# Graph attention on one core: masks of two source slices as 16-bit halves of one PSUM bank, and four shared banks for TensorE in place of two

## The chip, the cores and the metric

One core of one Trainium2 chip runs the whole program. The metric is device time in microseconds (us), the median of the runs of one kernel on one chip.

## The reference

For each of 16 graphs of 512 nodes with 384 features and a boolean 512x512 adjacency, four layers follow each other. Each is `x = x + layer(relu(layernorm(x)), adj)`. Layers 0, 2 and 3 are graph attention (GAT) with 12 heads of 32 features; layer 1 is ordinary masked attention with 6 heads of 64.

```python
h = einsum('bnd,ade->bane', feat_in, W)
th = tanh(h)
attn = leaky_relu(th @ w_src + swap(th @ w_dst), 0.2)
attn = softmax(where(adj, attn, -999.0), axis=-1)
feat_out = elu(heads_joined(einsum('banm,bame->bane', attn, h) + b))
gate = sigmoid(feat_in @ H_w.T + H_b)
return gate * feat_out + (1.0 - gate) * feat_in
```

## The kernel before

Everything is float32. The stages run one after the other: GAT over 16 graphs (layer 0), masked attention over 16 graphs (layer 1), GAT over 32 graphs (layers 2 and 3). One *period* of a GAT stage handles one graph `i` in its attention part, while the projections of graph `i+1` and the transposes of graph `i+2` are made between the attention's pieces. Loops carry two periods per turn.

The attention of a graph is six *visits* (`attend`, three groups of four heads, two halves of the source nodes each, a half being two slices of 128 nodes). For a visit VectorE makes eight tiles `wts` (`weights`, L1031: the larger of a row `vb` and a column scalar `ucol`, times the mask of that slice, read from PSUM). TensorE then multiplies them, 16 times L502 and 16 times L505 (each instruction pair of a float32 matmul counted), into `acc` (bank 4) and `den` (bank 5). VectorE can be two visits ahead: `wts` has two buffers.

Between the visits TensorE works through `RING`, 20 tasks written out by hand. Each fills one PSUM bank, which ScalarE empties in the same order (`empty`, `empty_back`):

- before visit 1: `den` (transposes of the denominators, L527), `H0` (a projection, six matmuls, L472), `bk0`, `bk1`, `bk2` (transposes of the previous graph's `acc`, L527; four each)
- before visit 2: `H1`, `H2`, `H3` (L472), `HT0`, `HT1`, `HT2` (transposes of `hb`, L478, four each; the last of each reads what `H3` left)
- before visit 3: `D` (scores, L482), whose maximum VectorE takes (`dmax`, L1011) ahead of the weights of visit 4
- before visit 4: `Z0` (L472), `C` (transposes of the score rows, L487), `Z1` (L472)
- before visit 5: `Z2`; after it: `Z3`, `T0`, `T1`, `T2` (transposes of the normalized graph, L466)

Task number `pos` uses bank `ring[pos % 2]`, banks 6 and 7. `free_bank` makes TensorE wait until ScalarE has emptied the bank's last task, which is the task before the last one. `HT0` also waits ahead of its fourth transpose for `H3` to be emptied.

PSUM has eight banks. Four hold the masks as float32, one for each slice of 128 source nodes; ScalarE writes them with `convert_mask` (L768), two instructions for each half, from bytes `maskb` that SyncE's queue loads from `adj_t`, the transposed adjacency, at 512 bytes a row. The masked attention of layer 1 uses the same banks for other things and reads its own masks from `maskb` on GpSimd.

The queues that matter: SyncE's queue carries, in each period, the load of `vb` for the next graph, a mask load, the store of the result and the load of `x`. Ahead of the first period it carries two mask loads, then `hbias`, `zbias` and a load of `x`. GpSimd does the elementwise work on results (`scale_o`, `result`, `skip_product`, `skip_sum`, `add_h`, `values`, `bias_z`).

```python
def bank_of(pos):
    return ring[pos % 2]
mask, acc, den, ring = banks[0:4], banks[4], banks[5], banks[6:8]
```

Of the kernel before, what the change touches and what calls it, by code (L numbers as in the profile page):

```python
# [4 lines left out]

F32 = mybir.dt.float32
F32R = mybir.dt.float32r
U8 = mybir.dt.uint8
ALU = mybir.AluOpType
ACT = mybir.ActivationFunctionType  # L10
# [53 lines left out]
def program(nc, x, adj, adj_t, gat_w, gat_wsd, gat_bias, wq, wk, wv, wf, mha_bias, mha_bf, out):  # L64
    ctx = ExitStack()
    with ctx:
        def sb(name, shape, dt=F32):
            return ctx.enter_context(nc.sbuf_tensor(name, shape, dt))
# [33 lines left out]

        rows = sb("rows", [P, N])
        vrow = sb("vrow", [P, N])
        maskb = sb("maskb", [P, 2, NT, N], U8)
        wcat = sb("wcat", [P, KC, 2 * D])
        wsd = sb("wsd", [P, KC, 32])
        hbias = sb("hbias", [P, D])
# [29 lines left out]
        probs = hn[:, 1, :, :].rearrange("p t d -> p (t d)").rearrange("p (r n) -> p r n", r=3)  # L138

        banks = [ctx.enter_context(nc.psum_tensor(f"bank{i}", [P, 512], F32))[:, :] for i in range(8)]  # L140
        mask, acc, den, ring = banks[0:4], banks[4], banks[5], banks[6:8]
        s_ps, pt_ps, ctx_ps, mring, out_ps = banks[0:2], banks[2:4], banks[4], banks[5:7], banks[7]

        vd = nc.dram_tensor("vd", [2, H, N], F32).ap()
# [122 lines left out]
            drain(end - 1, 1)  # L267

        def bank_of(pos):
            return ring[pos % 2]  # L270

        def mha_units(eng, pre, at, drain):
            pre(0, 0)
# [16 lines left out]
        def _(sp):  # L290
            sp.sem_inc(stored, 1)

            def load_mask(s, src):
                sp.dma_start(maskb[:, s], src.rearrange("(t p) n -> p t n", p=P)).then_inc(mask_in[s], 16)

            def gat(first, layers, off):
                src = x if first == 0 else out
# [44 lines left out]
                def period(i, s, prev, nxt, k2, k3):  # L342

                    late_v(i, s)
                    if k2 is not None:
                        sp.wait_ge(mask_ready, 2 * i + 2)
                        met(sp)
                        load_mask(s, adj_t[k2])
                    if nxt:
                        v_to_dram(i + 1, 1 - s)  # L350
                        early_v(i + 1, 1 - s)
                    if prev is not None:
                        store(i - 1, prev)
                    if k3 is not None:
                        load_x(i + 1, 1 - s, k3)

                if first:
                    sp.wait_ge(m_negm_ready, B)
                load_mask(0, adj_t[0])
                load_mask(1, adj_t[1])  # L360
                hbias_load(1 if first else 0)
                zbias_load(1 if first else 0)
                load_x(first, 0, 2)
# [68 lines left out]
        def _(pe):  # L432
# [3 lines left out]

            def free_bank(i, pos, prev):

                p = pos - 2
                while p >= 0 and not prev and RING[p] in BACK:  # L440
                    p -= 2
                if p < 0:
                    p += NR
                    if not (isinstance(i, int) and i < 0):
                        pe.wait_ge(task_free, (i + 1) * NTASK + TASK[RING[p]] + 1)
                    else:
                        pe.wait_ge(task_free, TASK[RING[p]] + 1)
                elif RING[p] in BACK:
                    pe.wait_ge(back_free, (i - 1) * NBACK + BACK[RING[p]] + 1)
                else:  # L450
                    g = i + 2 if RING[p][0] == "T" else i + 1
                    pe.wait_ge(task_free, g * NTASK + TASK[RING[p]] + 1)

            def task(i, s, key, prev, first=False):

                kind, n = key
                pos = RING.index(key)
                bank = bank_of(pos)
                g = i + 2 if kind == "T" else i + 1
                if not first or n == 2:  # L460
                    free_bank(i, pos, prev)
                if kind == "T":
                    if n == 0:
                        pe.wait_ge(hn_ready, g + 1)
                    for t in range(NT):
                        last = nc.tensor.transpose(bank[:, t * P:(t + 1) * P], hn[:, s, t, n * P:(n + 1) * P], ident[:, :])  # L466
                elif kind in "HZ":
                    cols = slice(0, D) if kind == "H" else slice(D, 2 * D)
                    if key == ("H", 0):
                        pe.wait_ge(task_free, g * NTASK + TASK["T", 2] + 1)  # L470
                    for c in range(KC):
                        last = nc.tensor.matmul(bank[:, 0:D], hnT[:, c, n * P:(n + 1) * P], wcat[:, c, cols],  # L472
                                                start=c == 0, stop=c == KC - 1)
                elif kind == "HT":
                    for t in range(NT):
                        if t == NT - 1 and n == 0:
                            pe.wait_ge(task_free, g * NTASK + TASK["H", 3] + 1)
                        last = nc.tensor.transpose(bank[:, t * P:(t + 1) * P], hb[:, t, n * P:(n + 1) * P], ident[:, :])  # L478
                elif kind == "D":
                    pe.wait_ge(task_free, g * NTASK + TASK["HT", 2] + 1)  # L480
                    for c in range(KC):
                        last = nc.tensor.matmul(bank[32 * c:32 * c + 32, :], wsd[:, c, :], thT[:, c, :],  # L482
                                                start=True, stop=True, tile_position=(0, 32 * c))
                else:
                    pe.wait_ge(task_free, g * NTASK + TASK["D", 0] + 1)
                    for t in range(NT):
                        last = nc.tensor.transpose(bank[:, t * P:(t + 1) * P], rows[:, t * P:(t + 1) * P], ident[:, :])  # L487
                last.then_inc(task_done, 1)
# [21 lines left out]
            def turn_back(i, s, key, prev=True, drained=False):  # L510

                kind, n = key
                pos = RING.index(key)
                bank = bank_of(pos)
                if drained:
                    if pos >= 2 and pos != 3:
                        pe.wait_ge(back_free, (i - 1) * NBACK + BACK[RING[pos - 2]] + 1)
                else:
                    free_bank(i, pos, prev)
                if kind == "den":  # L520
                    pe.wait_ge(den_free, i)
                    src = denT[:, :]
                else:
                    pe.wait_ge(acc_free, (i - 1) * GROUPS + n + 1)
                    src = accT[:, n, :]
                for t in range(NT):
                    last = nc.tensor.transpose(bank[:, t * P:(t + 1) * P], src[:, t * P:(t + 1) * P], ident[:, :])  # L527
                last.then_inc(back_done, 1)
# [167 lines left out]
        def _(act):  # L696
# [65 lines left out]
            def convert_mask(i, s, half_of, seen):  # L762

                if half_of == 0:
                    act.wait_ge(mask_in[s], seen)
                at_least(act, wts_ready, i * VISITS - 1 + half_of)
                for t in (2 * half_of, 2 * half_of + 1):
                    last = nc.scalar.activation(mask[t][:, :], maskb[:, s, t, :], ACT.Copy)  # L768
                last.then_inc(mask_ready, 1)

            def copy_acc(i, g):
                act.wait_ge(visit_done, i * VISITS + 2 * g + 2)
# [195 lines left out]
        def _(dve):  # L968
# [49 lines left out]
            def weights(i, s, v):  # L1018
                g, half_of = v // 2, v % 2
                if half_of == 0:  # L1020
                    dve.wait_ge(v_in[g], 16 * i + 16)
                if g == 0:
                    dve.wait_ge(mask_ready, 2 * i + 1 + half_of)
                if v == 0:
                    dve.wait_ge(task_free, i * NTASK + TASK["C", 0] + 1)
                if not (isinstance(i, int) and i == 0 and v < 2):
                    dve.wait_ge(visit_done, i * VISITS + v - 1)
                for tt in range(2):
                    t = 2 * half_of + tt
                    for q in range(Q):  # L1030
                        last = nc.vector.scalar_tensor_tensor(out=wts[:, v % 2, tt, q, :], in0=vb[:, Q * g + q, :],  # L1031
                                                              scalar=ucol[:, s, t, Q * g + q:Q * g + q + 1], in1=mask[t][:, :],
                                                              op0=ALU.max, op1=ALU.mult)
                last.then_inc(wts_ready, 1)

# [163 lines left out]
        def _(pool):  # L1199
# [105 lines left out]
            def mha(before):  # L1305
# [4 lines left out]
                def mask(i, s):  # L1310
                    pool.wait_ge(mask_in[s], 8 * (i + before - s) + 16)
                    met(pool)
                    nc.gpsimd.tensor_scalar(negm[:, s, :, :], maskb[:, s, :, :], -1.0, -NEG, ALU.add, ALU.mult).then_inc(m_negm_ready, 1)

                def scale(i, u):
                    r = u % 3
# [35 lines left out]
def layout(inputs):  # L1352
# [5 lines left out]

    gat = ("L0_gnn_", "L2_gnn_", "L3_gnn_")
    adj = a("adj")  # L1360
    wsd = np.zeros((len(gat), P, KC, 32), np.float32)
    for l, g in enumerate(gat):
        for h in range(H):
# [3 lines left out]
    return {  # L1367
        "x": np.ascontiguousarray(a("x")),
        "adj": np.ascontiguousarray(adj),
        "adj_t": np.ascontiguousarray(adj.transpose(0, 2, 1)),  # L1370

        "gat_w": np.stack([np.concatenate([a(g + "W").transpose(1, 0, 2).reshape(D, D), a(g + "H_w").T], 1) for g in gat]),
        "gat_wsd": wsd,
# [21 lines left out]
```

## Time and profile before

| what | value |
|---|---|
| median of 3 runs | 3441.64 us (3441.02 to 3446.97) |
| the profiled execution | 3441.07 us, its span 3439.3 us |
| TensorE matmul busy | 3237.9 us, 94% of the span |
| VectorE busy | 2631.8 us, 77% |
| ScalarE busy | 1773.6 us, 52% |
| GpSimd busy | 1686.9 us, 49% |
| mean granted TensorE clock | 0.986 |

The time is the span and 1.8 us around it. A busy share is over the whole program, which has stages of different kinds: the first GAT stage ends near 774 us, the second begins near 1907 us and lasts to the end. Matmuls overlap in the pipeline, and their ends are modelled, so the distance between the starts of instructions tells more than their durations.

### The profile page before, as it was taken

The page shows a single profiled execution, that of the slowest core. Times are in us where ns is not written, and L with a number is a line of the kernel's source. Part 1 is how long each engine was busy: PE and PEld are TensorE (multiplying, and loading weights), DVE is VectorE, ACT ScalarE, POOL GpSimd, SP SyncE. Part 2 cuts the span into 40 slices and gives each one's busy share as a digit, 9 for nine tenths or more (in the row PEclk, how much of TensorE's full clock was granted, in tenths as well). Part 3 has the DMA queues.
Part 4 walks back from the last instruction along what each step waited for, and adds up shares of the span by engine and source line. Part 5 has one row for each costly group of instructions (what it writes and reads, how often), then busy time and mean ns, then how long its engine had stood idle before and what let it go on. Part 6 is the DMA issues. An engine that isn't in the chain of part 4 may idle for free.

```text
span 3439.3 us, 56766 instructions
## 1 busy us (share of the span) xinstructions
PE 3237.9 (94%) x18528; PEld 1535.6 (45%) x18528; DVE 2631.8 (77%) x5099; ACT 1773.6 (52%) x3249; POOL 1686.9 (49%) x924
## 2 busy tenths in 40 slices
PE   6999999986999999999999799999999999999996
PEld 3444444433555555555555344444443444444442
DVE  4888888874667667766666388888888888888886
ACT  3445445434666666656665344454454445545542
POOL 3556556652333333333333245656555565655565
PEclk9999999998999999999999899999999999999998
DMA  2233333212000100110010323332233333223331
GB/s 106 95 117 116 116 116 116 99 61 85 32 32 33 60 31 31 40 53 31 31 49 19 102 108 117 116 115 89 97 107 134 120 117 114 89 96 109 117 105 65
DMA packets 136247, 291.31 MB, mean 85 GB/s; under 512 B 7008, under 2 KB 115936, under 8 KB 117664
## 3 DMA queue, kind: packets, MB, share of 16 engines
q1 hardware_dynamic: 130096, 280.11, 23.6%
q10 hardware_dynamic: 6000, 9.54, 0.8%
q8 instruction: 52, 0.85, 0.1%
q14 instruction: 99, 0.81, 0.1%
HBM read 238.11 MB, written 51.51 MB: 84 GB/s over the span
## 4 chain that ended last, share of the span: by engine, by line
PE 69%; ACT 3%; issue 2%; DVE 1%; DMA 0%; POOL 0%; POOLq 0%; DVEq 0%; SPq 0%; ACTq 0%
PE bank L472 16%; PE bank L502 10%; PE bank L505 10%; PE bank L604 7%; PE bank L637 5%; PE bank L616 5%; PE bank L625 4%; PE bank L647 4%; PE bank L597 4%; PE bank L527 2%; PE bank L466 1%; PE bank L478 1%; ACT hb L723 1%; ACT zb L727 1%; PE bank L482 1%
## 5 line engine op out<-in xcount | busy, mean ns | idle before, releaser
L1031 DVE SCALAR_TENSOR_TENSOR wts<-vb,ucol,bank 128x512 f32<-128x512 f32 x2304 | 1532.5, 738 | 107.4 <-PE bank L505 84.9
L472 PE MATMUL bank<-wcat,hnT 128*128 128x384 f32 x2304 | 820.0, 500 | 10.0 <-ACT hnT L719 1.6
L502 PE MATMUL bank<-wts,negm 128*32 128x512 f32 x4608 | 681.9, 604 | 28.5 <-DVE wts L1031 20.1
L505 PE MATMUL bank<-wts,negm 128*3 128x512 f32 x4608 | 672.8, 596 | 0.0
L472 PEld LDWEIGHTS bank<-wcat,hnT 128*128 128x128 f32 x2304 | 417.1, 191 | 418.5 <-issue 128.9
L1321 POOL TENSOR_SCALAR hn<-ex,rinv 128x512 f32<-128x512 f32 x384 | 265.3, 692 | 666.2 <-DVE rinv L1133 408.0
L1141 DVE COPY wts<-bank 128x512 f32<-128x512 f32 x384 | 260.3, 678 | 171.9 <-PE bank L625 171.5
L913 ACT ACTIVATE ex<-o,nmax 128x512 f32<-128x512 f32 x384 | 275.8, 718 | 154.0 <-DVE nmax L1125 135.1
L1239 POOL TENSOR_TENSOR gate<-zb,zbias 128x1536 f32<-128x1536 f32 x48 | 167.8, 3496 | 353.3 <-ACT zb L727 353.3
L1125 DVE CUSTOM_DVE_ANT_0 o<-bank,negm 128x512 f32<-128x512 f32 x384 | 263.5, 686 | 62.1 <-PE bank L616 43.0
L505 PEld LDWEIGHTS bank<-wts,negm 128*3 128x3 f32 x4608 | 132.5, 86 | 364.5 <-issue 364.5
L616 PE MATMUL bank<-k_parts,q_parts 128*128 128x512 f32 x768 | 274.8, 439 | 15.2 <-DVE nmax L1125 12.2
L1245 POOL TENSOR_TENSOR o<-o,rcp 128x1536 f32<-128x1536 f32 x48 | 133.4, 2780 | 313.6 <-ACT o L759 313.6
L502 PEld LDWEIGHTS bank<-wts,negm 128*32 128x32 f32 x4608 | 137.7, 110 | 319.5 <-issue 286.4
L1262 POOL TENSOR_TENSOR res<-ex,skip 128x1536 f32<-128x1536 f32 x48 | 166.3, 3464 | 212.6 <-DVE ex L1047 212.6
L604 PE MATMUL bank<-hnT,wcat 128*128 128x512 f32 x576 | 262.9, 592 | 1.2 <-ACT hnT L883 1.2
L727 ACT ACTIVATE zb<-bank 128x384 f32<-128x384 f32 x192 | 94.2, 491 | 299.0 <-PE bank L472 299.0
L625 PEld LDWEIGHTS bank<-ident,hn 128*128 128x128 f32 x1536 | 189.8, 141 | 110.1 <-issue 76.4
L625 PE MATMUL bank<-ident,hn 128*128 128x128 f32 x1536 | 231.1, 273 | 3.9 <-DVE wts L1141 1.9
L723 ACT ACTIVATE hb<-bank 128x384 f32<-128x384 f32 x192 | 93.3, 486 | 217.5 <-PE bank L472 217.5
L1011 DVE TENSOR_REDUCE dm<-bank 96x1 f32<-96x512 f32 x48 | 33.0, 688 | 221.1 <-PE bank L482 221.1
L637 PE MATMUL bank<-wts,skip 128*64 128x512 f32 x768 | 175.4, 598 | 0.8 <-DVE wts L1141 0.8
(97 smaller groups left out, 4411.9 us busy)
## 6 DMA issues: line engine op xcount, KB each, us to landing
vb<-vd SPq DMA_DIRECT2D x144, 1024.0 KB, 8.2
out<-res SPq DMA_DIRECT2D x64, 768.0 KB, 9.6
xin<-out SPq DMA_DIRECT2D x44, 768.0 KB, 7.9
maskb<-adj_t SPq DMA_DIRECT2D x48, 256.0 KB, 6.0
res<-out SPq DMA_DIRECT2D x16, 768.0 KB, 4.7
xin<-x SPq DMA_DIRECT2D x14, 768.0 KB, 7.9
maskb<-adj SPq DMA_DIRECT2D x16, 256.0 KB, 6.4
xin<-out ACTq DMA_DIRECT2D x4, 768.0 KB, 6.3
```

The lines of the kernel that those rows point to most:

```text
L472: last = nc.tensor.matmul(bank[:, 0:D], hnT[:, c, n * P:(n + 1) * P], wcat[:, c, cols], start=c == 0, stop=c == KC - 1)
L502: nc.tensor.matmul(acc[32 * q:32 * q + 32, :], vals[:, s, t, Q * g + q, :], wts[:, v % 2, tt, q, :], start=t == 0, stop=t == NT - 1, tile_ ...
L505: last = nc.tensor.matmul(den[32 * q:32 * q + GROUPS, :], dden[:, s, t, Q * g + q, 2 - g:5 - g], wts[:, v % 2, tt, q, :], start=g == 0 and ...
L604: last = nc.tensor.matmul(bank[:, :], w[:, k, c * P:(c + 1) * P], hnT[:, k, :], start=k == 0, stop=k == KC - 1)
L616: last = nc.tensor.matmul(s_ps[u % 2][:, :], q_parts[:, h, t * P:(t + 1) * P], k_parts[:, part, h, :], start=part == 0, stop=part == 1)
L625: last = nc.tensor.transpose(pt_ps[u % 2][:, k * P:(k + 1) * P], probs[:, u % 3, k * P:(k + 1) * P], ident[:, :])
L637: last = nc.tensor.matmul(ctx_ps[64 * a:64 * a + 64, :], mv_tile[:, s, k, h * MD:(h + 1) * MD], probT[:, (s + q) % 2, a, k, :], start=k == ...
L913: nc.scalar.activation(expd[:, r, :], scores[:, r, :], ACT.Exp, bias=nmax[:, r:r + 1], scale=-1.0, accum_out=rsum[:, r:r + 1]).then_inc(m_ ...
L1031: last = nc.vector.scalar_tensor_tensor(out=wts[:, v % 2, tt, q, :], in0=vb[:, Q * g + q, :], scalar=ucol[:, s, t, Q * g + q:Q * g + q + 1 ...
L1125: nc.vector.tensor_tensor_reduce(out=scores[:, r, :], in0=s_ps[u % 2][:, :], in1=negm[:, s, u % NT, :], scale=-1.0, scalar=3e38, op0=ALU.a ...
L1141: nc.vector.tensor_copy(probT[:, (s + q) % 2, h % 2, :, t * P:(t + 1) * P], pt_ps[u % 2].rearrange("p (k n) -> p k n", k=NT)).then_inc(m_p ...
L1321: nc.gpsimd.tensor_scalar(probs[:, r, :], expd[:, r, :], rinv[:, r:r + 1], 1.0, ALU.mult, ALU.mult).then_inc(m_prob_ready, 1)
```

## The change

Two masks share a PSUM bank. The host lays `adj_t` out so that a 32-bit word holds the mask of one source slice in its low 16 bits and that of the other slice of the half in its high 16 bits. ScalarE copies such words as int32, one instruction for each half of the sources in place of two, and VectorE reads a mask as every second 16-bit element of the bank. That leaves four banks for `RING`. A mask load carries 4096 bytes for each partition in place of 2048. The waits follow: a task waits for the one four before it, and `HT0` waits for `H2` ahead of its first transpose, since the bank no longer implies it, and for `H3` ahead of its fourth as before. Layer 1 reads its masks through a view of the same tile and is otherwise as it was.

```diff
-        maskb = sb("maskb", [P, 2, NT, N], U8)
+        maskb = sb("maskb", [P, 2, 2, N, 4], U8)
...
-        mask, acc, den, ring = banks[0:4], banks[4], banks[5], banks[6:8]
+        mask, acc, den, ring = banks[0:2], banks[4], banks[5], (banks[2], banks[3], banks[6], banks[7])
+        mask_words = [m.bitcast(I32) for m in mask]
+        mask_of = [m.bitcast(U16).rearrange("p (n k) -> p k n", k=2) for m in mask]
...
         def bank_of(pos):
-            return ring[pos % 2]
+            return ring[pos % len(ring)]
...
+            def load_mask_words(s, src):
+                sp.dma_start(maskb[:, s], src).then_inc(mask_in[s], 16)
...
-                p = pos - 2
+                p = pos - len(ring)
                 while p >= 0 and not prev and RING[p] in BACK:
-                    p -= 2
+                    p -= len(ring)
...
-                if not first or n == 2:
+                if not first:
                     free_bank(i, pos, prev)
...
-                        if t == NT - 1 and n == 0:
-                            pe.wait_ge(task_free, g * NTASK + TASK["H", 3] + 1)
+                        if t % 3 == 0 and n == 0:
+                            pe.wait_ge(task_free, g * NTASK + TASK["H", 3 if t else 2] + 1)
...
-                    if pos >= 2 and pos != 3:
-                        pe.wait_ge(back_free, (i - 1) * NBACK + BACK[RING[pos - 2]] + 1)
+                    if pos >= len(ring):
+                        pe.wait_ge(back_free, (i - 1) * NBACK + BACK[RING[pos - len(ring)]] + 1)
...
-                for t in (2 * half_of, 2 * half_of + 1):
-                    last = nc.scalar.activation(mask[t][:, :], maskb[:, s, t, :], ACT.Copy)
-                last.then_inc(mask_ready, 1)
+                nc.scalar.activation(mask_words[half_of], maskb[:, s, half_of, :, :].rearrange("p n b -> p (n b)").bitcast(I32),
+                                     ACT.Copy).then_inc(mask_ready, 1)
...
-                                                              scalar=ucol[:, s, t, Q * g + q:Q * g + q + 1], in1=mask[t][:, :],
+                                                              scalar=ucol[:, s, t, Q * g + q:Q * g + q + 1], in1=mask_of[half_of][:, tt, :],
                                                               op0=ALU.max, op1=ALU.mult)
...
+    adj_t = np.zeros((B, P, 2, N, 4), np.uint8)
+    adj_t[..., 0::2] = adj.transpose(0, 2, 1).reshape(B, 2, 2, P, N).transpose(0, 3, 1, 4, 2)
```

## Rows read from the trace of the kernel before

**Rows 1.** The page: busy time of the engines, and TensorE's in 40 slices.

```profile
PE 3237.9 (94%) x18528; PEld 1535.6 (45%) x18528; DVE 2631.8 (77%) x5099; ACT 1773.6 (52%) x3249; POOL 1686.9 (49%) x924
...
PE   6999999986999999999999799999999999999996
```

**Rows 2.** Busy time by stretch (PE, PEld, DVE, ACT, POOL; clock; DMA share; GB/s).

```profile
417.67:463.40 45.73, 44.72 (x290) 19.00 (x291) 38.93 (x66) 22.50 (x39) 27.20 (x11) 1.00 0.31 109
463.40:509.33 45.93, 44.87 (x291) 18.98 (x291) 39.38 (x66) 23.00 (x41) 27.65 (x11) 1.00 0.32 109
2800.00:3300.00 500.00, 488.50 (x3160) 207.56 (x3162) 428.25 (x712) 246.69 (x426) 298.05 (x109) 1.00 0.32 110
```

**Rows 3.** Timeline from 401 to 438 us: TensorE's tasks, start and duration in us.

```profile
401.35 0.60 PE L487 MATMUL bank<-ident,rows 128*128 128x128 f32 x4
...
402.10 2.20 PE L472 MATMUL bank<-wcat,hnT 128*128 128x384 f32 x6
...
404.23 1.06 PE L502 MATMUL bank<-wts,negm 128*32 128x512 f32 x8
...
413.50 2.20 PE L472 MATMUL bank<-wcat,hnT 128*128 128x384 f32 x6
...
415.54 1.94 PE L466 MATMUL bank<-ident,hn 128*128 128x128 f32 x12
...
416.28 0.96 PEld L466 LDWEIGHTS bank<-ident,hn 128*128 128x128 f32 x8 [0.38 <-ACT zb L727]
...
421.24 0.66 PE L527 MATMUL bank<-ident,denT 128*128 128x128 f32 x4
...
421.73 2.10 PE L472 MATMUL bank<-wcat,hnT 128*128 128x384 f32 x6
...
423.67 0.60 PE L527 MATMUL bank<-ident,accT 128*128 128x128 f32 x4
...
424.49 1.20 PE L527 MATMUL bank<-ident,accT 128*128 128x128 f32 x8 [0.22 <-ACT hb L723]
...
425.61 1.07 PE L502 MATMUL bank<-wts,negm 128*32 128x512 f32 x8
...
435.09 0.49 PE L478 MATMUL bank<-ident,hb 128*128 128x128 f32 x3
...
435.84 0.77 PE L478 MATMUL bank<-ident,hb 128*128 128x128 f32 x5 [0.25 <-ACT hb L723]
...
436.86 0.66 PE L478 MATMUL bank<-ident,hb 128*128 128x128 f32 x4 [0.25 <-ACT thT L729]
...
437.44 1.06 PE L502 MATMUL bank<-wts,negm 128*32 128x512 f32 x8
```

**Rows 4.** Timeline of TensorE alone, the last task and first visit of a plain period.

```profile
2595.80 1.94 PE L466 MATMUL bank<-ident,hn 128*128 128x128 f32 x12
2597.68 1.06 PE L502 MATMUL bank<-wts,negm 128*32 128x512 f32 x8
```

**Rows 5.** The same timeline as rows 3: VectorE and ScalarE.

```profile
404.72 1.11 ACT L768 ACTIVATE bank<-maskb 128x512 f32<-128x512 uint8 x2
...
429.32 5.36 DVE L1031 SCALAR_TENSOR_TENSOR wts<-vb,ucol,bank 128x512 f32<-128x512 f32 x8 [1.47 <-PE bank L505]
...
436.20 1.08 ACT L729 ACTIVATE thT<-bank 128x512 f32<-128x512 f32 x2 [0.42 <-PE bank L478]
...
441.99 0.69 DVE L1011 TENSOR_REDUCE dm<-bank 96x1 f32<-96x512 f32 x1 [3.85 <-PE bank L482]
...
443.18 7.32 DVE L1031 SCALAR_TENSOR_TENSOR wts<-vb,ucol,bank 128x512 f32<-128x512 f32 x11
```

**Rows 6.** The page: the mask loads (KB each, us from issue to landing).

```profile
maskb<-adj_t SPq DMA_DIRECT2D x48, 256.0 KB, 6.0
```

**Rows 7.** Timeline: a wait at the start, and the one at the change of layers.

```profile
11.36 0.51 POOL L1268 TENSOR_SCALAR hbias<-hbias 128x384 f32<-128x384 f32 x1 [7.56 <-DMA zbias<-gat_bias]
...
2647.82 1.94 PE L502 MATMUL bank<-wts,negm 128*32 128x512 f32 x8 [4.41 <-DMA wsd<-gat_wsd]
```

More of the change, by code:

```diff
@@ L7 @@
 F32R = mybir.dt.float32r
+I32 = mybir.dt.int32
+U16 = mybir.dt.uint16
 U8 = mybir.dt.uint8
@@ L140, in program @@
         banks = [ctx.enter_context(nc.psum_tensor(f"bank{i}", [P, 512], F32))[:, :] for i in range(8)]
-        mask, acc, den, ring = banks[0:4], banks[4], banks[5], banks[6:8]
+        mask, acc, den, ring = banks[0:2], banks[4], banks[5], (banks[2], banks[3], banks[6], banks[7])
+        mask_words = [m.bitcast(I32) for m in mask]
+        mask_of = [m.bitcast(U16).rearrange("p (n k) -> p k n", k=2) for m in mask]
+        adj_bytes = maskb[:, :, :, :, :].rearrange("p s h n b -> p s (h n b)")[:, :, 0:NT * N].rearrange("p s (t n) -> p s t n", t=NT)
         s_ps, pt_ps, ctx_ps, mring, out_ps = banks[0:2], banks[2:4], banks[4], banks[5:7], banks[7]
@@ L293, in load_mask @@
             def load_mask(s, src):
-                sp.dma_start(maskb[:, s], src.rearrange("(t p) n -> p t n", p=P)).then_inc(mask_in[s], 16)
+                sp.dma_start(adj_bytes[:, s], src.rearrange("(t p) n -> p t n", p=P)).then_inc(mask_in[s], 16)
+            def load_mask_words(s, src):
+                sp.dma_start(maskb[:, s], src).then_inc(mask_in[s], 16)
             def gat(first, layers, off):
@@ L347, in period @@
                         met(sp)
-                        load_mask(s, adj_t[k2])
+                        load_mask_words(s, adj_t[k2])
                     if nxt:
@@ L358, in gat @@
                     sp.wait_ge(m_negm_ready, B)
-                load_mask(0, adj_t[0])
-                load_mask(1, adj_t[1])
+                load_mask_words(0, adj_t[0])
+                load_mask_words(1, adj_t[1])
                 hbias_load(1 if first else 0)
@@ L437, in free_bank @@
             def free_bank(i, pos, prev):
-                p = pos - 2
+                p = pos - len(ring)
                 while p >= 0 and not prev and RING[p] in BACK:
-                    p -= 2
+                    p -= len(ring)
+                if p >= 0 and RING[p] in BACK:
+                    pe.wait_ge(back_free, (i - 1) * NBACK + BACK[RING[p]] + 1)
+                    return
+                of = i + 1
                 if p < 0:
                     p += NR
[L444 to L451, printed above, removed]
+                    of = i
+                g = of + 1 if RING[p][0] == "T" else of
+                if not (isinstance(g, int) and g < 0):
                     pe.wait_ge(task_free, g * NTASK + TASK[RING[p]] + 1)
@@ L1312, in mask @@
                     met(pool)
-                    nc.gpsimd.tensor_scalar(negm[:, s, :, :], maskb[:, s, :, :], -1.0, -NEG, ALU.add, ALU.mult).then_inc(m_negm_ready, 1)
+                    nc.gpsimd.tensor_scalar(negm[:, s, :, :], adj_bytes[:, s, :, :], -1.0, -NEG, ALU.add, ALU.mult).then_inc(m_negm_ready, 1)
                 def scale(i, u):
@@ L1369, in layout @@
         "adj": np.ascontiguousarray(adj),
-        "adj_t": np.ascontiguousarray(adj.transpose(0, 2, 1)),
+        "adj_t": adj_t,
         "gat_w": np.stack([np.concatenate([a(g + "W").transpose(1, 0, 2).reshape(D, D), a(g + "H_w").T], 1) for g in gat]),
```

## The prediction

> **What bounds the kernel now.** I read the page first: TensorE is busy in 94% of the span and in nine tenths or more of nearly every slice [rows 1]. Then the busy time by stretch. In a GAT period TensorE is busy 44.72 of 45.73 us at a clock of 1.00, VectorE 38.93, ScalarE 22.50, and DMA takes a third [rows 2]. So a GAT period is TensorE's, and VectorE is the only engine near it. Last the timeline, where I read starts rather than durations. The reader should look for pieces of equal work that take unequal time.
>
> A transpose costs 0.11 us in a row without waits: four last 0.60 or 0.66 and three 0.49 [rows 3]. The step from a last transpose into a visit costs 0.09 more: `HT2` takes 0.58 from its start to the visit (436.86 to 437.44), `den` 0.49 to the projection behind it (421.24 to 421.73), and both begin after a pause. A projection takes 1.94 behind transposes without a pause (421.73 to 423.67) and 2.04 after a visit or a pause (413.50 to 415.54). Against this, `bk` takes 1.94, `HT` 2.35, `C` 0.75, `Z1` 2.13 and `T` 1.88 [rows 3, 4]. The brackets name who releases them, ScalarE's copy of `hb`, `thT` or `zb`: the task two places ahead, that is, a bank. One of them is no bank: `HT0`'s fourth transpose (435.84) waits for `H3`, which it reads.
>
> **Four banks in place of two, by task.** In all of them the task four places back has been emptied long before.
>
> - `bk0` to `bk2`: now 423.67 to 425.61, 1.94. Twelve transposes at 0.11 and the step of 0.09 make 1.40. Saved 0.54. `bk2` now waits for `den`, which is emptied while `H0` runs. It happens in the 44 periods that have both a graph before and one after.
> - `HT`: 2.35 now. The pause before the fourth transpose stays, and so does the 0.05 that the restart behind it costs. The pause before `HT2` goes: `HT2` starts 1.02 after 435.84, where five transposes and that restart need 0.60, so 0.42, and its own restart of 0.05 goes with it. Saved 0.47, in 46 periods.
> - `C` and `Z1`: `C` takes 0.75 where 0.44 do, 0.31 saved; `Z1` then starts without a pause and sheds 0.10. 0.41, in 46 periods.
> - `T`: 1.88 against 1.40, 0.47 (in most periods; 43 count, as the one at the change of layers, below, gains nothing).
>
> Sum: 44 x 0.54 = 23.8, 46 x 0.47 = 21.6, 46 x 0.41 = 18.9, 43 x 0.47 = 20.2, together 84.5 us. A period of 45.73 becomes 43.84.
>
> **The turn of the loop.** Fifteen of the periods last 0.20 to 0.25 longer, always at the loop's turn, as 45.93 against 45.73 [rows 2]; the extra lies between `T2` and the visit. I read it as TensorE's instruction stream coming late because it stood at `T2`'s wait a microsecond earlier. Without that wait it can run ahead. Bounds 0 and 15 x 0.21; I take 3.1.
>
> **Masks on ScalarE.** One instruction in place of two for each half: 1.11 for two now [rows 5], so about 0.6 each saved if a 32-bit copy costs what the 8-bit one does. It is hidden by TensorE in a period. Nothing shows a copy of int32; at double the price it would be where it was.
>
> **Masks on VectorE.** `wts` costs 5.36 us for eight, 0.67 each [rows 5]. Reading every second 16-bit element of PSUM is in no row. Below: nothing, one element per step as now. Above: each element takes two steps; of the 0.67 some 0.53 would then come twice, if the fixed part is as in other rows, so +0.53 each. I take nothing. Cover: the weights of visit 4 start at 443.18 and end at 448.54. Visit 4 is due at 450.21: 404.23 lies 13.44 ahead of the visit at 417.67, of which 0.25 is a long `T` (2.13 against 1.88), and the next visit 0 comes at 463.40. So 1.67 are spare, 1.26 after `C` and `Z1` shrink, or 0.16 for each of eight. Visit 5 leaves 1.6 over sixteen, 0.10 each. In all, 43.84 less 38.93 over 48 is 0.10 as well. Up to +0.10 us an instruction nothing happens. As `D` itself comes 1.01 earlier in the period, VectorE's idle 3.85 before it shrinks to about 2.8 [rows 5].
>
> **Behind the shorter waits.** ScalarE empties `bk0` to `bk2` at about 0.57 to 0.60 each (two `thT` in 1.08 [rows 5]) while TensorE fills one in 0.44. So `bk2` is emptied only about 0.25 earlier, and `scale_o`, `exps` and `finish` move by that. `finish` is followed by the 2.8 above, so nothing on the path waits.
>
> **Loads.** A mask load doubles to 512 KB; now 256 KB land in 6.0 us [rows 6]. It is issued a period and more before its use, so it is hidden within the stages. At the start it is not: `zbias` stands behind two mask loads on SyncE's queue, and GpSimd's first work waits for it until 11.36 [rows 7]. Half a megabyte more could cost 0 to 2 us; I take 1. At the change of layers the visit at 2647.82 waits for weights [rows 7], whose load was issued once the projections were done; a shorter `T` ahead of it is handed back, hence 43.
>
> **Prologues and ends.** Each stage's first tasks lose the pauses of `T2` and `HT2` and two mask copies: some 1.2 each, 2.4. The last period of each stage is VectorE's; 0.3 each.
>
> Sum: 84.5 + 3.1 + 2.4 + 0.6 - 1.0 = 89.6. From the profiled 3441.07 this gives 3351.5; the median of the runs is 0.6 above that execution, so 3352.
>
> **Weighed against the skill.** By the idle that the brackets show, a period could save 0.22 at `bk` and 0.25 at `HT2`, while `T` and `C` show none [rows 3]; 46 x 0.47 = 22 and thus 3419. The Trainium skill (Perfetto Trace Analysis, Identifying the Most-Contended Engine) calls matmul busy time a poor measure of the distance to the roof, because matmuls are pipelined. The trace agrees, by a `T` that shows no idle and takes 1.88 where 1.40 would do; by that rule the start distances count, and the sum is the 84.5 above.
>
> **The rivals.**
>
> - *VectorE becomes the bound*, the other side. Place: `wts`, by slower reads of half words. Decides from about +0.10 an instruction; the whole gain is lost near +0.13 (45.73 less 38.93 over 48 is 0.14). At +0.53 a period is 38.93 + 25.4 + 0.5, 64.8, and 48 of them add 19.1 each: 4360. At +0.2: 49.0, 3600. For it: no such read in the trace. Against: ScalarE's bytes to float32 take what float32 takes.
> - *The long pauses go and the restarts stay*: each transposes' task still waits a little, as ScalarE is slower than TensorE there (0.57 against 0.44). Then `bk` saves 0.38, `C` 0.31, `HT` 0.41, `T` 0.31: 62 to 64 us, with nothing from the turn 3378.
> - *Only the shown idle comes back*: 3419.
> - *No change*: TensorE waits for data, not for banks. The pauses before `bk1`, `HT2` and `T1` speak against it, as what they read had been ready. The Trainium skill (TensorE: Matmul & The Clock Gate, HAM oscillation) tells of a kernel where PSUM double buffering gave no further gain; by that example this one would stay at 3441. Rows 3 show pauses here that name ScalarE's copies.
>
> **How the numbers follow.** Forecast 0.72, its own range 3345 to 3365 (turn of the loop 0 to 3, start 0 to 2, a tenth of the sum). Restarts stay 0.12. Shown idle only 0.04. No change 0.03. VectorE slower 0.07. The last 0.02 is for less than 3345. Range 3344 to 3385, which holds the forecast and most of the restarts. A measurement tells about 0.2% (7 us) from no change. Faster: 0.72 + 0.12 + 0.04 + 0.02 = 0.90; same 0.03; slower 0.07.
>
> **What would show it.** In a period without a turn: visit 0 to visit 0 in 43.84; `bk` and `T` 1.40 to the next visit, `HT` 1.87, `C` 0.44, `Z1` 2.03; one pause left, before `HT0`'s fourth transpose; `wts` at 0.67; L768 once a half at about 0.6; VectorE's idle before L1011 about 2.8. It is wrong if `wts` lasts over 0.77, if a bracket at L502 names VectorE, or if twelve transposes still take over 1.5.

## The result and the profile after

The changed kernel takes 3355.5 us (median of 4 runs, 3353.7 to 3357.5) against 3443.5 before (4 runs). The ratio is 0.9742, with a 95% interval from 0.9727 to 0.9756. The forecast was 3352, in a range from 3344 to 3385. The execution profiled below lasted 3357.3 us with a span of 3355.2.

The page after, engine by engine, answers to [rows 1]:

```profile
PE 3188.9 (95%) x18528; PEld 1543.0 (46%) x18528; DVE 2625.4 (78%) x5099; ACT 1698.9 (51%) x3153; POOL 1688.2 (50%) x924
...
PE   6999999976999999999999799999999999999996
```

TensorE runs the same 18528 matmuls and yet is "busy" for 49 us less. Those microseconds were pauses that the page had counted as work: the busy share rose from 94 to 95% while 84 us went. The Trainium skill (Perfetto Trace Analysis, Identifying the Most-Contended Engine) warns of this measure. The trace agrees: a period showed 1.01 us of idle and gave up 1.89.

Busy time of two GAT periods in a row, the second with the turn of a loop at its end, answers to [rows 2]:

```profile
404.47:448.31 43.84, 43.59 (x292) 19.05 (x291) 39.05 (x66) 21.19 (x38) 27.49 (x11) 1.00 0.34 121
448.31:492.15 43.84, 43.59 (x292) 19.05 (x291) 39.10 (x66) 21.20 (x38) 27.48 (x11) 1.00 0.34 120
```

Both take 43.84, the number forecast, where 45.73 and 45.93 stood. TensorE's idle in a period fell from 1.01 to 0.25. The timeline of the first, TensorE's tasks, answers to [rows 3, 4]:

```profile
408.53 2.10 PE L480 MATMUL bank<-wcat,hnT 128*128 128x384 f32 x6
...
410.47 1.47 PE L535 MATMUL bank<-ident,accT 128*128 128x128 f32 x12
...
411.87 1.07 PE L510 MATMUL bank<-wts,negm 128*32 128x512 f32 x8
...
421.35 0.49 PE L486 MATMUL bank<-ident,hb 128*128 128x128 f32 x3
...
422.10 1.20 PE L486 MATMUL bank<-ident,hb 128*128 128x128 f32 x9 [0.25 <-ACT hb L731]
...
423.23 1.07 PE L510 MATMUL bank<-wts,negm 128*32 128x512 f32 x8
...
433.12 0.60 PE L495 MATMUL bank<-ident,rows 128*128 128x128 f32 x4
...
433.56 2.10 PE L480 MATMUL bank<-wcat,hnT 128*128 128x384 f32 x6
...
435.59 1.07 PE L510 MATMUL bank<-wts,negm 128*32 128x512 f32 x8
...
446.91 1.47 PE L474 MATMUL bank<-ident,hn 128*128 128x128 f32 x12
...
448.31 1.06 PE L510 MATMUL bank<-wts,negm 128*32 128x512 f32 x8
```

`bk` now goes from 410.47 to 411.87, 1.40; `HT` from 421.35 to 423.23, 1.88; `C` from 433.12 to 433.56, 0.44; `Z1` to 435.59, 2.03; `T` from 446.91 to 448.31, 1.40. One bracket is left, before `HT0`'s fourth transpose, and it names ScalarE's copy of what `H3` made.

VectorE and ScalarE in the same period, and the mask loads on the page (KB each, us to landing), answer to [rows 5, 6]:

```profile
415.58 5.35 DVE L1038 SCALAR_TENSOR_TENSOR wts<-vb,ucol,bank 128x512 f32<-128x512 f32 x8 [0.75 <-PE bank L513]
...
427.78 0.69 DVE L1018 TENSOR_REDUCE dm<-bank 96x1 f32<-96x512 f32 x1 [3.38 <-PE bank L490]
...
436.09 0.60 ACT L775 ACTIVATE bank<-maskb 128x512 int32<-128x512 int32 x1
```

```profile
L1038 DVE SCALAR_TENSOR_TENSOR wts<-vb,ucol,bank 128x512 f32<-128x512 f32 x2304 | 1528.4, 737 | 62.0 <-PE bank L513 43.9
...
maskb<-adj_t SPq DMA_DIRECT2D x48, 512.0 KB, 7.3
```

Eight weights take 5.35 as before: every second 16-bit element of PSUM is read at the speed of float32. A copy of int32 takes 0.60, as one of bytes did. A load of twice the size lands 1.3 us later, far ahead of its use.

### The profile page after: what moved, and what is told of

Read it like the earlier page. It is cut to its first block, busy times and chain, and to the rows that moved or that the text cites. A ratio compares the mean times of both kernels' runs of the same rounds, so it can differ in the third digit from the quotient of the medians.

```text
span 3355.2 us, 56623 instructions
## 1 busy us (share of the span) xinstructions
PE 3188.9 (95%) x18528; PEld 1543.0 (46%) x18528; DVE 2625.4 (78%) x5099; ACT 1698.9 (51%) x3153; POOL 1688.2 (50%) x924
## 4 chain that ended last, share of the span: by engine, by line
PE 71%; issue 2%; DVE 2%; ACT 1%; DMA 0%; POOL 0%; POOLq 0%; DVEq 0%; SPq 0%; ACTq 0%
PE bank L480 15%; PE bank L510 10%; PE bank L513 10%; PE bank L612 7%; PE bank L624 5%; PE bank L645 5%; PE bank L633 4%; PE bank L605 4%; PE bank L655 4%; PE bank L535 2%; PE bank L474 1%; PE bank L486 1%; PE bank L490 1%; DVE wts L1038 1%; ACT hb L731 0%
```

## The experiments

Each is an edit of the changed kernel. A "period" is from one visit 0 of TensorE to the next, in full periods without a turn of the loop.

### The masks alone

```diff
-        mask, acc, den, ring = banks[0:2], banks[4], banks[5], (banks[2], banks[3], banks[6], banks[7])
+        mask, acc, den, ring = banks[0:2], banks[4], banks[5], banks[6:8]
...
-                p = pos - len(ring)
+                p = pos - 2
```

with the other waits of `free_bank`, `task` and `turn_back` as they were before.

> The masks of the change (16-bit halves, one ScalarE copy for each half, 512 KB loads), but two shared banks and the waits of the kernel before. Theory (the gain is the waits for banks): 3441 as before, within 4 us; a plain GAT period 45.73, with bk 1.94, HT 2.35, C 0.75, T 1.88 as before. Rival (the gain comes from the lighter ScalarE or the other load): part or all of the 88 us appear, a period below 45.6.

Measured: 3439.3 us (10 runs), ratio to before 0.9985 (0.9976 to 0.9995). The period is 45.73, and its timeline has the old pauses:

```profile
424.73 0.60 PE L536 MATMUL bank<-ident,accT 128*128 128x128 f32 x4
425.55 1.19 PE L536 MATMUL bank<-ident,accT 128*128 128x128 f32 x8 [0.22 <-ACT hb L732]
...
436.90 0.77 PE L487 MATMUL bank<-ident,hb 128*128 128x128 f32 x5 [0.25 <-ACT hb L732]
437.92 0.65 PE L487 MATMUL bank<-ident,hb 128*128 128x128 f32 x4 [0.25 <-ACT thT L738]
...
462.59 1.95 PE L475 MATMUL bank<-ident,hn 128*128 128x128 f32 x12
```

The layout of the masks buys the 0.15% between the medians (0.05 to 0.24), and nothing in a period. All else is the banks and their waits.

### Doubled mask copies

```diff
+                nc.scalar.activation(pad[:, half_of, :], maskb[:, s, half_of, :, :].rearrange("p n b -> p (n b)").bitcast(I32), ACT.Copy)
                 nc.scalar.activation(mask_words[half_of], maskb[:, s, half_of, :, :].rearrange("p n b -> p (n b)").bitcast(I32),
```

> The changed kernel with the mask copies of ScalarE doubled, the second of each going to an unused tile, so that ScalarE has as many instructions as before. Theory (the saved copies are hidden by TensorE): a plain period 43.84, the whole within 3 us of the changed kernel, the prologues up to 1.2 us longer each. Rival (ScalarE's lighter load is a part of the gain): a period above 43.9.

Measured: 3352.6 us (4 runs), ratio 0.9727 (0.9712 to 0.9742), period 43.84. ScalarE's lighter load is worth nothing that can be measured, as forecast: TensorE hides it.

### Three banks

```diff
-        mask, acc, den, ring = banks[0:2], banks[4], banks[5], (banks[2], banks[3], banks[6], banks[7])
+        mask, acc, den, ring = banks[0:2], banks[4], banks[5], (banks[2], banks[6], banks[7])
```

with the wait taken from the last task on the same bank.

> The changed kernel with three shared banks in place of four (bank 3 unused). Theory (a task only has to skip over two tasks whose banks are still full): three are enough, since the task three places back is emptied in time everywhere; a plain period 43.84 and 3355 in all, T2 at most 0.05 late behind Z3. Rival (each bank more gives more): a period between 44 and 45.5, some 3365 to 3420.

Measured: 3350.1 us (4 runs), ratio 0.9731 (0.9715 to 0.9748). The plain period is 43.84. The third bank brings the whole gain of a plain period, and the fourth nothing more there. At the 15 turns of a loop, though, `T` takes 1.53 to 1.65, so 0.13 to 0.25 more and 2.3 us in all, where the expectation allowed 0.05. The whole time is not longer for it, as this profile's beginnings of the stages are shorter (the first visit comes at 48.94). The timeline of one such `T` and of a plain one:

```profile
399.76 1.47 PE L474 MATMUL bank<-ident,hn 128*128 128x128 f32 x12
401.30 0.64 PE L510 MATMUL bank<-wts,negm 128*32 128x512 f32 x4
...
443.74 1.47 PE L474 MATMUL bank<-ident,hn 128*128 128x128 f32 x12
445.14 0.64 PE L510 MATMUL bank<-wts,negm 128*32 128x512 f32 x4
```

The twelve transposes last 1.47 in both, so `T2` starts without a pause; but the visit comes after 1.54 in the first and after 1.40 in the second. Here `T2` waits for `Z3`, whose bank comes free just in time: in the second, ScalarE is done with it at 444.43 (below), and the third group of four transposes is due at 444.62 (443.74 and eight times 0.11).

```profile
443.94 0.49 ACT L735 ACTIVATE zb<-bank 128x384 f32<-128x384 f32 x1 [1.02 <-PE bank L480]
```

### The waits of T, and of bk

```diff
+            def two_before(i, pos, key):
+                if key in (('T', 1), ('T', 2)):
+                    of = RING[pos - 2]
...
+                        pe.wait_ge(task_free, (i + 2 if of[0] == "T" else i + 1) * NTASK + TASK[of] + 1)
```

called behind `free_bank`; in the three other kernels the tuple holds `T1` alone, `T2` alone, and `bk1` and `bk2`.

> The changed kernel, in which T1 and T2 wait in addition for the task two places before, as they did with two banks. Theory (terms add up, and the longer period at the loop's turn comes from T2's wait): T back at 1.88, a plain period 44.31, and 0.20 to 0.25 more in some of the loop's turns, so 43 x 0.47 + 3.1 = 23 us over the changed kernel, 3379. Rival for the turn (it is a matter of the whole stream or of alignment): 3375 to 3376, no period longer than the plain one.

> The changed kernel, in which T1 alone waits in addition for Z3, two places before. Theory (a turn of the loop is late where TensorE's stream has stood at a wait shortly before it, and eight transposes, 0.88 us, after T1's wait leave it more room than the four after T2's): T 1.75 to 1.79 in a plain period (a pause of 0.31 and restarts of 0.05), and less than 0.10 more at the turns. Rival (any pause in T brings the turn's 0.20 to 0.25): the full extra in about 15 periods.

> The changed kernel, in which T2 alone waits in addition for T0, two places before. Theory: a pause ahead of T2 of some 0.30, T 1.70 to 1.80 in a plain period, and 0.20 to 0.25 more in about 15 of the loop's turns. Rival (the turn's extra belongs to T1's wait or to both together): no extra at the turns.

> The changed kernel, in which bk1 and bk2 wait in addition for the task two places before. Theory: bk back at 1.94 and nothing else, a plain period 44.38, 44 x 0.54 = 23.8 over the changed kernel, 3379, and no longer periods at the loop's turns, as this wait lies far from the turn. Rival (a pause there is taken up by a later one): less than 15 us more.

| waits added | time, us (runs) | plain period | T (bk) | late at the turns |
|---|---|---|---|---|
| none (the changed kernel) | 3355.5 (4) | 43.84 | 1.40 | 0 of 15 |
| T1, T2 | 3376.3 (4) | 44.31 | 1.87 | 15 of 15, 3.8 us in all |
| T1 | 3368.8 (1) | 44.20 | 1.77 | 0 of 15 |
| T2 | 3375.9 (1) | 44.31 | 1.87 | 15 of 15, 3.2 us in all |
| bk1, bk2 | 3375.6 (1) | 44.38 | 1.40 (bk 1.94) | 0 of 15 |

The loops have 15 turns in all, and "late" counts those whose `T` lasts more than 0.03 us over a plain one; the kernel before has 15, and 3.5 us in all. The three kernels with a wait in `T` also have five periods ahead of the loops whose `T` is 0.06 to 0.14 longer. No turn lies there. A `T` of the kernel with both waits, plain and at a turn:

```profile
361.30 1.94 PE L483 MATMUL bank<-ident,hn 128*128 128x128 f32 x12
363.18 0.64 PE L519 MATMUL bank<-wts,negm 128*32 128x512 f32 x4
...
405.61 1.94 PE L483 MATMUL bank<-ident,hn 128*128 128x128 f32 x12
407.74 0.64 PE L519 MATMUL bank<-wts,negm 128*32 128x512 f32 x4 [0.19 <-issue]
```

and of the kernel with `T2`'s wait alone:

```profile
318.41 1.04 PE L483 MATMUL bank<-ident,hn 128*128 128x128 f32 x8
319.69 0.66 PE L483 MATMUL bank<-ident,hn 128*128 128x128 f32 x4 [0.25 <-ACT hnT L737]
320.50 1.07 PE L519 MATMUL bank<-wts,negm 128*32 128x512 f32 x8
```

The kernel with `T1`'s wait alone, at a turn, where it takes 1.76:

```profile
406.43 1.84 PE L483 MATMUL bank<-ident,hn 128*128 128x128 f32 x12
408.19 1.07 PE L519 MATMUL bank<-wts,negm 128*32 128x512 f32 x8
```

Three things follow. Terms of different tasks add up: `T`'s waits give 0.47 a period and `bk`'s 0.54. The banks' part of `HT` (0.47) and `C` with `Z1` (0.41) have no run of their own; they are read from the two timelines, and together they are what is left of the 1.89. Within `T` the terms do not add up, and there the expectation for `T2` alone (1.70 to 1.80) missed: `T` is 1.87 with that wait alone too, since `T2` is released when `T0` is emptied, at a time that `T1`'s pause does not move. And the late turns come with `T2`'s wait: `T1`'s alone makes none late. So the theory for both waits held, though its 3379 was 3 us too high, and the time that came is the one that the rival without late turns had given. The run with three banks adds that no pause is needed: a wait that is met only just in time, 0.44 us of transposes before the turn, is enough. That fits a stream of instructions which passes the wait late and then has too little work queued to cover the loop's turn; the queue itself is in no row, so this last step is argued.

### One and two more weights for each visit

```diff
+                for n in range(1):
+                    nc.vector.scalar_tensor_tensor(out=pad[:, v % 2, n, :], in0=vb[:, Q * g, :],
+                                                   scalar=ucol[:, s, 2 * half_of, Q * g:Q * g + 1], in1=mask_of[half_of][:, 0, :],
+                                                   op0=ALU.max, op1=ALU.mult)
```

and `range(2)` in the other.

> The changed kernel with one more weights instruction of VectorE for each visit, nine for eight, as if each cost 0.08 us more. Theory (1.26 us are spare ahead of visit 4, 1.6 ahead of visit 5, and 4.9 in a period): a plain period stays at 43.84; the prologues and the last periods, which wait for VectorE, add some 6 us, 3357 to 3364. Rival (VectorE is already the bound next door, and some wait of its own uses up the spare time): a period of 44.2 and more, 3375 upwards.

> The changed kernel with two more weights instructions of VectorE for each visit, ten for eight, as if each cost 0.17 us more. Theory (VectorE is then the bound): its work in a period is 38.9 + 12 x 0.67 = 47.0, and with its waits a period takes 47.0 to 47.8, so 48 x 3.2 to 3.9 over the changed kernel, 3510 to 3550, slower than the kernel before. Rival (the visits hide more of it): a period under 46.5, below 3490.

Measured: 3360.2 us (2 runs), period 43.84, with one more; 3519.6 us (2 runs), ratio 1.0212 (1.0179 to 1.0245), with two more. Busy time of a period of either (TensorE first, VectorE third):

```profile
403.00:446.84 43.84, 43.59 (x292) 19.03 (x291) 42.82 (x72) 21.30 (x38) 27.48 (x11) 1.00 0.36 123
```

```profile
430.01:477.11 47.10, 43.78 (x291) 19.02 (x290) 46.67 (x78) 21.15 (x38) 27.44 (x11) 1.00 0.33 109
```

The first has VectorE busy in 98% of a period that is not a hundredth longer. In the second, visits wait for VectorE:

```profile
463.60 1.07 PE L511 MATMUL bank<-wts,negm 128*32 128x512 f32 x8 [1.97 <-DVE wts L1043]
...
470.10 1.07 PE L511 MATMUL bank<-wts,negm 128*32 128x512 f32 x8 [0.73 <-DVE wts L1043]
```

So the cover forecast for a dearer read, up to about 0.10 us an instruction, holds at 0.08 and is gone at 0.16 (46.67 less 39.05 over 48, where 0.17 had been put), and the rival's price is real; its condition was not met.

### The changed kernel once more

> The changed kernel once more. Theory (its executions differ by how long TensorE stays at the lower clock at the stages' beginnings): every plain period 43.84 again, and the span differs from the first profile's 3355.2 by the time of visit 0 of the first period and of the attention's first tasks alone; 3350 to 3358. Rival (the 3.5 us over the forecast lie in the periods): periods that differ between the profiles.

Measured: 3353.6 us (4 runs), ratio 0.9734 (0.9719 to 0.9749), period 43.84 throughout. Its span is 4.3 us shorter than the first profile's. The largest difference, 4.05, lies in the prologue of the second GAT stage, from the first transpose to visit 0: 36.07 us in the first profile, 32.02 in this one. That is not where the expectation had put it: visit 0 of the first period comes 1.5 us earlier (52.05), but the attention stage is no shorter, 1128.8 against 1128.1, and its first projections are slower rather than faster. Busy time and clock (the last column but two) of the 45 us there, first profile and this one:

```profile
1890.00:1935.00 45.00, 28.48 (x98) 16.56 (x102) 9.84 (x24) 16.88 (x33) 12.54 (x8) 0.73 0.33 127
```

```profile
1886.00:1931.00 45.00, 25.79 (x106) 15.02 (x110) 11.94 (x32) 16.88 (x33) 12.56 (x8) 0.81 0.39 142
```

### HT in another order, and TensorE kept busy

```diff
+                    if n == 0:
+                        pe.wait_ge(task_free, g * NTASK + TASK["H", 2] + 1)
+                    for t in range(NT - 1):
+                        nc.tensor.transpose(bank[:, t * P:(t + 1) * P], hb[:, t, n * P:(n + 1) * P], ident[:, :])
+                    if n < 2:
+                        return
+                    pe.wait_ge(task_free, g * NTASK + TASK["H", 3] + 1)
+                    for m in range(KC):
+                        nc.tensor.transpose(bank_of(RING.index(("HT", m)))[:, (NT - 1) * P:NT * P], hb[:, NT - 1, m * P:(m + 1) * P],
+                                            ident[:, :]).then_inc(task_done, 1)
```

> The changed kernel with the transposes of HT in another order: the first three of HT0, HT1 and HT2, then the fourth of each, which reads what H3 left. It needs three banks at once. Theory (the pause left in a period, 0.42 and a restart of 0.05, is the wait for H3's copy, which nine transposes of 0.11 cover): HT 1.40, a plain period 43.37, 46 x 0.47 = 21.6 less, 3334. Rival (ScalarE, which now gets three full banks at once, makes D or visit 2 wait): HT 1.40 but a new pause at D or visit 2, 3345 to 3360.

Measured: 3332.3 us (4 runs), ratio 0.9676 (0.9660 to 0.9692), period 43.37. Its timeline:

```profile
418.47 1.15 PE L486 MATMUL bank<-ident,hb 128*128 128x128 f32 x9
...
419.46 0.49 PE L491 MATMUL bank<-ident,hb 128*128 128x128 f32 x3
...
419.88 1.06 PE L517 MATMUL bank<-wts,negm 128*32 128x512 f32 x8
```

`HT` takes 1.41, no bracket is left, and neither `D` nor visit 2 waits. It beats both kernels, and it needs three banks open at once, which two could not give.

The second kernel adds work in TensorE's idle stretches ahead of the stages:

```diff
+            def keep_busy(count):
+                for n in range(count):
+                    nc.tensor.transpose(acc[:, (n % NT) * P:(n % NT + 1) * P], ident[:, :], ident[:, :])
```

> The kernel with the HT transposes reordered, and TensorE kept busy by 90, 180 and 90 transposes of the identity, which nobody reads, in its three long idle stretches ahead of the stages. They add matmuls that the result doesn't need. Theory (what this work left unexplained, the first GAT stage 1.8 us later and the attention stage's start 5 us longer than before, is TensorE at its lower clock after the idle stretches, which lasts longer in one execution than in another): the granted clock stays at its upper level through the stages' first tasks, the first visit comes near 49 us and the attention's first tasks take 5.4 in place of 7.3; 8 to 18 us less than with the reordering alone, 3315 to 3324. Rival (the stages' beginnings are set by ScalarE, VectorE and loads): within 3 us of 3332.

Measured: 3327.1 us (5 runs, 3321.9 to 3333.7), ratio 0.9663 (0.9649 to 0.9676), which overlaps that of the reordering alone, and the median lies above the 3315 to 3324 expected. Nor is it within 3 us of 3332, as the rival had it. The mean granted clock is 0.987 to 0.991 in these five executions and 0.985 in all four of the reordering alone, so the clock did rise. The profiled execution (span 3320.0, clock 0.991) is the fastest of the five. The attention stage's first tasks, in the changed kernel and in this one:

```profile
770.03 2.89 PE L602 MATMUL bank<-ident,hn 128*128 128x128 f32 x12 [22.59 <-ACT hn L881]
773.70 7.33 PE L612 MATMUL bank<-hnT,wcat 128*128 128x512 f32 x12 [0.78 <-ACT hnT L890]
```

```profile
757.57 1.09 PE L614 MATMUL bank<-ident,hn 128*128 128x128 f32 x8 [1.93 <-ACT hn L894]
758.91 0.66 PE L614 MATMUL bank<-ident,hn 128*128 128x128 f32 x4 [0.25 <-ACT hnT L903]
760.35 5.39 PE L624 MATMUL bank<-hnT,wcat 128*128 128x512 f32 x12 [0.78 <-ACT hnT L903]
```

After 22.59 us idle the twelve projections take 7.33, with work in the gap 5.39. The clock of the 30 us from the first transpose on was 0.82 there and 1.00 here, between its two levels of 1.2 and 2.4 GHz. But 5.39 also comes without such work. In the kernel before, after 22.48 us idle, and in the one with `T1`'s wait alone, after 22.59:

```profile
800.61 5.39 PE L604 MATMUL bank<-hnT,wcat 128*128 128x512 f32 x12 [0.78 <-ACT hnT L883]
```

```profile
778.67 5.39 PE L622 MATMUL bank<-hnT,wcat 128*128 128x512 f32 x12 [0.78 <-ACT hnT L900]
```

The clock of the same 30 us is 0.95 in both. The same holds for the first visit: 48.86 here against 54.85 with the reordering alone, but 48.94 with three banks and nothing added. What this profile shows and no other does is that the program's first twelve transposes run fast already, in 1.53 (2.82 in the changed kernel). Its attention stage takes 1122.1; the reordering alone took 1127.5, the kernel before 1122.8. So the added work raises the clock, but whether it makes every execution faster, the five runs leave open.

## Why the prediction was right

- **What bounds the kernel**: right. The lengths read from starts, not durations, gave the four terms of a period.
- **The terms** `bk` 0.54, `HT` 0.47, `C` and `Z1` 0.41, `T` 0.47: each measured within 0.01, and the period at 43.84. From visit 0 to the last visit the first GAT stage is 27.8 us shorter and the second 60.5, together 88.3; the forecast had 84.5, 3.1 and 0.6, or 88.2, for this. That the sums agree to 0.1 is in part luck: the two periods at the change of layers gave 4.3 where 3.3 had been put, the first periods of the two stages 2.2 in place of 2.7, and the stretches from the last visit 0 to the last visit 0.2 in place of 0.6.
- **The turn of the loop**: right that it vanishes and that `T2`'s wait carries it. Its size was a little low: the 15 turns were 0.20 to 0.32 late, 3.5 us in all, against 3.1. The runs narrow it: no pause is needed.
- **Masks on VectorE and ScalarE**: taken at nothing, measured at nothing (737 against 738 ns; 0.60 a copy), and the cover at 1.26 ahead of visit 4 is there: weights end at 434.32 (428.97 and eight times 0.67), visit 4 starts at 435.59.
- **VectorE's idle before the maximum**: 3.38, not the "about 2.8" of the forecast. That step failed: it took all the 1.01 of `bk` and `HT` off the idle, but the weights of visit 3 wait for visit 1 and move by `bk`'s 0.54 themselves, so only `HT`'s 0.47 comes off 3.85. It had no price.
- **The emptying of `bk2`**: "only about 0.25 earlier" was too little. `scale_o` starts 8.29 us behind visit 0 (412.76 less 404.47) where it had started 8.72 behind it (426.39 less 417.67), 0.43 earlier, since ScalarE no longer pauses between the three. This had no price either.
- **Loads at the start**: "I take 1" was too much. GpSimd's first work starts 0.6 earlier (10.76 against 11.36) and its second instruction 0.2 later (12.33 against 12.11).
- **Prologues and ends**: "some 1.2 each, 2.4" is the term that was off. Visit 0 of the first period came 1.8 later (53.57 against 51.73), and the attention stage took 1128.1 in place of 1122.8. The sum outside the GAT stages came to a loss of 4.2 where a gain of 1.4 had been put. Less the 0.1 that the GAT stages gave over, this is the 5.5 by which the profiled span exceeds the forecast; between the medians 88.0 were saved where 89.6 had been put. The pauses themselves went: the first projection starts 0.6 earlier. What came instead is TensorE's lower clock at the beginnings. The clock was 0.82 in the 30 us from the attention's first transpose on, where the kernel before had 0.95, and the next eighteen projections of the first prologue took 8.09 where they had taken 6.07:

```profile
26.14 6.07 PE L472 MATMUL bank<-wcat,hnT 128*128 128x384 f32 x18 [0.58 <-ACT hb L723]
```

```profile
26.00 8.09 PE L480 MATMUL bank<-wcat,hnT 128*128 128x384 f32 x18 [0.58 <-ACT hb L731]
```

Executions differ in this with no edit between them: the changed kernel's second profile is 4.3 us shorter at the same periods. Nor are the waits the cause, as with the masks alone the attention stage takes 1129.3. What stays open is whether the new masks have a part in the attention stage's 5.3: every profile of a kernel with them and without added transposes has 1125.2 or more there, and of the kernel before there is one profile. Against a part speaks the kernel with `T1`'s wait, whose twelve projections take 5.39 as before; its attention stage takes 1126.6.

The rivals: VectorE as the bound was priced rightly, and its condition not met. Restarts that stay, and the shown idle alone, are excluded by `bk` and `T` at 1.40. That TensorE waits for data and not for banks is true of one pause alone, the 0.47 that `HT` kept and that its other order then removed.

## What to carry to other kernels

Read TensorE by the distance between starts of equal pieces of work, and name each difference's releaser: the sum of such differences gave the gain to within about 0.1% of the time. Count how many tasks' banks are still full when a task begins; one bank beyond that was enough here in a plain period. With three banks open at once the part of the tasks that waits for data can come last, which was worth 0.47 us a period more. A bank's wait just ahead of a loop's turn can cost more than its pause, here 0.13 to 0.34 us on top. And before a difference of a few us is put down to an edit, look at a second profile of the same kernel: here two differ by 4.3.

## What the hardware showed that I had not expected

- A wait that is met just in time, with no pause in TensorE's work, still makes the visit behind a loop's turn 0.13 to 0.25 us late (three banks), while one 0.44 us further from the turn, with a pause of its own, makes none of the 15 turns late.
- VectorE at 98% busy beside TensorE at 99% costs the period nothing. One more instruction a visit on top, 46.7 us of busy time, no longer fits into 43.84, and the period becomes VectorE's 47.1.
- From 17 to 32 us, the first 15 us of TensorE's work, the clock column says 1.00, while the first six matmuls of 384 columns take 4.18 as against 2.20 later: the rows show the lower level where the column does not.

```profile
21.24 4.18 PE L480 MATMUL bank<-wcat,hnT 128*128 128x384 f32 x6 [0.78 <-ACT hnT L727]
```

```profile
17.00:32.00 15.00, 13.00 (x31) 7.62 (x32) 0.57 (x6) 4.37 (x8) 4.59 (x3) 1.00 0.17 52
```
